# Expert weights in slots by kind: rest rows of down for two pairs in one transfer, a fourth slot for gate weights

**Trace summary.** One profiled execution on the slowest core, in us unless ns is written; L12 is line 12 of the kernel. 1 busy time (PEld: TensorE's weight loads), 2 busy tenths in 40 slices (PEclk: granted clock), 3 DMA queues, 4 the chain that ended last, 5 costly groups with the idle time before them and its releaser, 6 DMA issues.

```text
span 736.8 us, 10464 instructions
## 1 busy us (share of the span) xinstructions
PE 665.6 (90%) x3620; PEld 321.6 (44%) x3620; DVE 317.4 (43%) x841; ACT 175.2 (24%) x344; POOL 147.1 (20%) x130
## 2 busy tenths in 40 slices
PE   6777999999998785999999999999999999999872
PEld 2234555444445443444444544444444544454320
DVE  2886588888886766121311321322212122131210
ACT  1113423423523314112212121122112122122110
POOL 1103203203202201111121121122112112121111
PEclk9998999999998899899999999999999999999996
DMA  8951362121023505799999999999999999999982
GB/s 290 333 212 53 106 224 68 28 65 43 27 100 106 185 18 176 236 366 357 347 337 354 359 358 361 351 346 373 350 322 340 370 345 342 354 357 354 349 229 29
DMA packets 43018, 182.73 MB, mean 248 GB/s; under 512 B 5467, under 2 KB 5595, under 8 KB 38243
## 3 DMA queue, kind: packets, MB, share of 16 engines
q1 hardware_dynamic: 34531, 161.99, 60.8%
q0 software_dynamic: 8448, 20.21, 12.0%
HBM read 167.24 MB, written 14.94 MB: 247 GB/s over the span
## 4 chain that ended last, share of the span: by engine, by line
PE 71%; DVE 10%; DMA 8%; issue 5%; ACT 3%; SPq 1%; POOL 1%; DVEq 0%; POOLq 0%; ACTq 0%
PE bank L1572 19%; PE bank L1302 13%; PE bank L1608 10%; PE bank L1442 10%; PE bank L1458 5%; DMA out<-work,list_out 5%; PE bank L1594 3%; PE bank L1322 3%; DMA wmem<-in_wq_t 2%; PE bank L1580 2%; PE bank L1297 2%; PE bank L1559 1%; DMA out<-work 1%; DVE work L1048 1%; DVE work L951 1%
## 5 line engine op out<-in xcount | busy, mean ns | idle before, releaser
L1302 PE MATMUL bank<-wmem,work 128*120 128x512 f32 x256 | 117.3, 615 | 7.0 <-DVE wmem L979 3.2
L1572 PE MATMUL bank<-ring,work 128*64 128x352 f32 x704 | 111.4, 469 | 6.6 <-DMA ring<-in_w_up 3.6
L1253 DVE COPY work<-bank 128x256 f32<-128x256 f32 x32 | 13.6, 424 | 221.5 <-PE bank L1580 221.5
L603 POOL DMA_INDIRECT out<-work,list_out x32 | 50.7, 1586 | 288.1 <-PE bank L1559 93.2
L1572 PEld LDWEIGHTS bank<-ring,work 128*64 128x64 f32 x704 | 53.2, 139 | 66.2 <-issue 51.0
L1442 PE MATMUL bank<-wmem,work 128*120 128x352 f32 x256 | 80.7, 468 | 0.0
L1302 PEld LDWEIGHTS bank<-wmem,work 128*120 128x120 f32 x256 | 47.3, 190 | 67.6 <-issue 60.1
L1608 PE MATMUL bank<-ring,work 128*64 128x512 f32 (+1 forms) x264 | 63.3, 614 | 5.0 <-DVE work L1254 3.8
L553 POOL TENSOR_TENSOR work<-work,seen 120x480 f32<-120x480 f32 x32 | 38.2, 1228 | 144.2 <-ACT work L690 144.2
L809 ACT COPY work<-bank 128x512 f32<-128x512 f32 x32 | 18.7, 585 | 167.4 <-PE bank L1608 167.4
L1442 PEld LDWEIGHTS bank<-wmem,work 128*120 128x120 f32 x256 | 46.6, 187 | 26.3 <-issue 2.2
(11 more groups left out here) (150 smaller groups left out, 754.6 us busy)
## 6 DMA issues: line engine op xcount, KB each, us to landing
ring<-in_w_gate SPq DMA_DIRECT2D x22, 1408.0 KB, 9.4
ring<-in_w_up SPq DMA_DIRECT2D x22, 1408.0 KB, 10.3
ring<-in_w_down SPq DMA_DIRECT2D x22, 1024.0 KB, 12.2
H<-in_w_gate SPq DMA_DIRECT2D x10, 1408.0 KB, 9.3
H<-in_w_up SPq DMA_DIRECT2D x10, 1408.0 KB, 10.0
wmem<-in_w_down SPq DMA_DIRECT2D x10, 1024.0 KB, 12.2
ring<-in_w_rest SPq DMA_DIRECT2D x22, 384.0 KB, 10.0
work<-in_x SPq DMA_DIRECT2D x8, 480.0 KB, 10.5
```

Source lines behind the costliest of these rows:

```text
L603: nc.gpsimd.indirect_dma_start(out=out, out_offset=bass.IndirectOffsetOnAxis(ap=list_out[:, q:q + 1], axis=0), in_=ys[q], in_offset=None, ...
L1302: ins = pe.matmul(b[0:TILE, 0:cols], of[:, c, :], w[:, c, :], start=(c == 0), stop=(c == n - 1))
L1572: ins = pe.matmul(bank[b][CAP * h:CAP * h + CAP, 0:I], xgT[i][:, c, CAP * h:CAP * h + CAP], w[:, h, c, :], start=(c == 0), stop=(c == KH - 1))
```

**Starting point.**

| what | value |
|---|---|
| median of 3 timed runs | 742.31 us (742.22 to 747.29) |
| profiled execution | 738.69 us, its span 736.8 us |
| TensorE busy | 665.6 us (90%) |
| VectorE, ScalarE, GpSimd busy | 317.4, 175.2, 147.1 us |
| moved by the transfers | 182.73 MB, 248 GB/s on average |
| share of the chain that ended last | TensorE 71%, VectorE 10%, transfers 8% |

**Computes.**

```python
h = tokenizer(x)                                  # LN, [960, 1024] @ [1024, 512], LN
h = h + attention(layer_norm(h))                  # 16 heads, squared scores, causal within 15
h = h + ffn(layer_norm(h))
# ffn: E, K, H, I = 64, 6, 512, 352; at most CAP = 64 tokens of a sort go to one expert
scores = softmax(x @ gate_w.T); topk_w, topk_i = top_k(scores, K)
...
g = einsum('ech,ehi->eci', buf, w_gate)           # w_gate, w_up [64, 512, 352]
u = einsum('ech,ehi->eci', buf, w_up)
y = einsum('eci,eih->ech', silu(g) * u, w_down)   # w_down [64, 352, 512]
out = combine(y, topk_w) + silu(x @ sw_gate) * (x @ sw_up) @ sw_down
```

**Change tried.** Gate, up, down and rest weights get slots by kind, with depths 4, 3, 3 and 2. The rest rows of two pairs lie side by side in memory and go in one transfer of 768 KB. Room for the fourth gate slot comes from scratch that only the dense stages use, so its first piece (pair 3) is sent once the last tile's lists are made and the first two gathers have landed; the second transfer of rest rows (pairs 2 and 3) follows it. Later pieces go in the order in which slots come free: gate of pair n + 4, up of n + 3, down of n + 2, and every other time rest. Some small tensors move to other places, and VectorE does the first pair's gating ahead of two small preparations.

```diff
-        WD = 2 * len(IC) * HID
-
-        def slot_of(gate, up, down, rest):
-
-            return gate, up, down, rest
-
-        def ring_slot(t):
-            d = 2 * FULL * HID
-            return slot_of(t[:, WD:WD + GU], t[:, WD + GU:WD + 2 * GU], t[:, 0:d], t[:, d:WD])
-
-        RING = 2 * GU + WD
-        ring0 = sb("ring0", [P, RING])
+        DOWN, REST = 2 * FULL * HID, 4 * HID
+
+        ring = sb("ring", [P, 2 * DOWN + REST + 4 * GU])
+        ring_gu = ring[:, 2 * DOWN + REST:2 * DOWN + REST + 4 * GU].rearrange("p (a n) -> p a n", a=4)
...
-        s_x = carve(2, KH * TILE).rearrange("p (c q) -> p c q", c=KH)
+        zeros = ring_gu[:, 3, 0:2 * HID]
+
+        s_x = sb("s_x", [P, KH, TILE])[:, :, :]
         s_a = carve(2, SI).rearrange("p (a n) -> p a n", a=2)
         s_hT = carve(2, 2 * len(HC) * TILE).rearrange("p (c q) -> p c q", q=TILE)
         s_y = carve(2, HID)
+        ys = [carve(2, HID)]
...
+        fourth_gate = carve(2, GU)
+
+        assert KI * HID + 2 * KH * HID <= sw_end <= sw_end + DOWN + REST <= WORDS + KH * E + TILES * E
+
+        DEPTH = (4, 3, 3, 2)
...
+        w_slot = [[ring_gu[:, 0], ring_gu[:, 2], h_mem[:, 0:GU], fourth_gate],
+                  [ring_gu[:, 1], ring_gu[:, 3], h_mem[:, GU:2 * GU]],
+                  [ring[:, 0:DOWN], ring[:, DOWN:2 * DOWN], wmem[:, sw_end:sw_end + DOWN]],
+                  [ring[:, 2 * DOWN:2 * DOWN + REST], wmem[:, sw_end + DOWN:sw_end + DOWN + REST]]]
...
-        def piece(sp, i, k, pair):
-
+        def piece(sp, k, n):
+
+            to = w_slot[k][n % DEPTH[k]]
             if k < 2:
-                of = (w_gate, w_up)[k][2 * pair:2 * pair + 2].rearrange("e (p c) i -> p e (c i)", p=P)
-                to = wslot[i][k].rearrange("p (e n) -> p e n", e=2)
+                of = (w_gate, w_up)[k][2 * n:2 * n + 2].rearrange("e (p c) i -> p e (c i)", p=P)
+                to = to.rearrange("p (e n) -> p e n", e=2)
             else:
-                n = P if k == 2 else I - FULL * P
-                of, to = (w_down, w_rest)[k - 2][pair * n:pair * n + n, :], wslot[i][k][0:n]
-            sp.dma_start(to, of).then_inc(w_in[i][k], 16)
-
-        def load_pair(sp, i, pair):
-            for k in range(PIECES):
-                piece(sp, i, k, pair)
-
-        def landed(eng, k, pair):
-
-            eng.wait_ge(w_in[pair % SLOTS][k], 16 * (pair // SLOTS) + 16)
+                rows = P if k == 2 else I - FULL * P
+                of, to = (w_down, w_rest)[k - 2][n * rows:n * rows + rows, :], to[0:rows]
+            sp.dma_start(to, of).then_inc(w_in[k][n % DEPTH[k]], 16)
+
+        def landed(eng, k, n):
+
+            eng.wait_ge(w_in[k][n % DEPTH[k]], 16 * (n // DEPTH[k]) + 16)
...
-            load_pair(sp, 0, 0)
+            for k in range(PIECES):
+                piece(sp, k, 0)
...
-            load_pair(sp, 1, 1)
+            for k in range(3):
+                piece(sp, k, 1)
...
-            piece(sp, 2, 3, 2)
...
-            piece(sp, 2, 1, 2)
+            piece(sp, 1, 2)
             sp.wait_ge(sc, 3)
             sp.dma_start(table[0:TOK, HID:ROW].rearrange("(t p) e -> p t e", p=TILE), logits[:, :, :])\
                 .then_inc(score_out, 16)
-            def gate_and_up(pair):
-                done(sp, g_mm, pair - SLOTS)
-                if SLOTS < pair < EPAIRS - 1:
-                    landed(sp, 1, pair - 1)
-                piece(sp, pair % SLOTS, 0, pair)
-                done(sp, u_mm, pair - SLOTS)
-                if SLOTS + 1 < pair < EPAIRS - 1:
+
+            def gate(pair):
+                done(sp, g_mm, pair - DEPTH[0])
+                if pair > DEPTH[0]:
+                    landed(sp, 1, pair - 2)
+                piece(sp, 0, pair)
+
+            def up(pair):
+                done(sp, u_mm, pair - DEPTH[1])
+                if pair > DEPTH[1]:
                     landed(sp, 2, pair - 2)
-                piece(sp, pair % SLOTS, 1, pair)
+                piece(sp, 1, pair)
 
             def down(pair):
-                done(sp, y_mm, pair - SLOTS)
-                if SLOTS < pair < EPAIRS - 2:
-                    landed(sp, 3, pair - 1)
-                piece(sp, pair % SLOTS, 2, pair)
-                if pair < EPAIRS - 2:
-                    landed(sp, 0, pair + 1)
-                piece(sp, pair % SLOTS, 3, pair)
-
-            gate_and_up(SLOTS)
-            for pair in range(SLOTS + 1, EPAIRS):
-                gate_and_up(pair)
-                down(pair - 1)
-            down(EPAIRS - 1)
+                done(sp, y_mm, pair - DEPTH[2])
+                if pair % 2 and pair > DEPTH[2] and pair + 1 < EPAIRS:
+                    landed(sp, 3, pair // 2)
+                piece(sp, 2, pair)
+
+            def rest(two):
+                done(sp, y_mm, 2 * two - 3)
+                if 2 * two + 2 < EPAIRS:
+                    landed(sp, 0, 2 * two + 2)
+                piece(sp, 3, two)
+
+            done(sp, idx_mm, TILES - 1)
+            sp.wait_ge(x2_out, 16 * TILES)
+            sp.wait_ge(score_out, 16)
+            for q in range(2):
+                sp.wait_ge(xg_in[q], 16)
+            piece(sp, 0, 3)
+            piece(sp, 3, 1)
+            for done_pairs in range(EPAIRS - 2):
+                if done_pairs + 4 < EPAIRS:
+                    gate(done_pairs + 4)
+                if done_pairs + 3 < EPAIRS:
+                    up(done_pairs + 3)
+                if done_pairs:
+                    down(done_pairs + 2)
+                    if done_pairs % 2 == 0:
+                        rest(done_pairs // 2 + 1)
...
+            gated(0, 0, 0, True)
+            v.wait_ge(score_out, 16)
+            first_taken(0, 0)
             spare_rows()
-            first_taken(0, 0)
-            gated(0, 0, 0, True)
...
-                whole = wslot[pair % SLOTS][2].rearrange("p (e c n) -> p e c n", e=2, c=FULL)
-                rest = wslot[pair % SLOTS][3].rearrange("p (e n) -> p e n", e=2)
-                for k in (2, 3):
-                    landed(pe, k, pair)
+                whole = w_slot[2][pair % DEPTH[2]].rearrange("p (e c n) -> p e c n", e=2, c=FULL)
+                two, one = divmod(pair, 2)
+                rest = w_slot[3][two % DEPTH[3]].rearrange("p (b e n) -> p b e n", b=2, e=2)[:, one]
+                landed(pe, 2, pair)
+                landed(pe, 3, two)
...
-    g['w_rest'] = down[:, whole:].reshape(pairs, 2, inner - whole, -1).transpose(0, 2, 1, 3)\
-        .reshape(pairs * (inner - whole), -1)
+    g['w_rest'] = down[:, whole:].reshape(pairs // 2, 4, inner - whole, -1).transpose(0, 2, 1, 3)\
+        .reshape(pairs // 2 * (inner - whole), -1)
```

More of the change, by code:

```diff
@@ L99, in build @@
         X2T = sb("X2T", [P, KH, TOK])
-        logits = sb("logits", [TILE, TILES, E])
         ident = sb("ident", [P, P])
@@ L104, in build @@
         GU = 2 * KH * I
-        WD = 2 * len(IC) * HID
-        def slot_of(gate, up, down, rest):
-            return gate, up, down, rest
-        def ring_slot(t):
-            d = 2 * FULL * HID
-            return slot_of(t[:, WD:WD + GU], t[:, WD + GU:WD + 2 * GU], t[:, 0:d], t[:, d:WD])
-        RING = 2 * GU + WD
-        ring0 = sb("ring0", [P, RING])
+        DOWN, REST = 2 * FULL * HID, 4 * HID
+        ring = sb("ring", [P, 2 * DOWN + REST + 4 * GU])
+        ring_gu = ring[:, 2 * DOWN + REST:2 * DOWN + REST + 4 * GU].rearrange("p (a n) -> p a n", a=4)
         WORDS = KI * HID + 4 * KH * HID
-        wmem = sb("wmem", [P, WORDS])
+        wmem = sb("wmem", [P, WORDS + KH * E + TILES * E])
         wt = wmem[:, 0:KI * HID].rearrange("p (c n) -> p c n", c=KI)
@@ L125, in build @@
         wq, wk, wv, wo = (attn_w(i) for i in range(4))
-        assert KH * SI <= KI * HID and KH * SI + 2 * len(HC) * HID <= 3 * KH * HID
+        gt = wmem[:, WORDS:WORDS + KH * E].rearrange("p (c n) -> p c n", c=KH)
+        logits = wmem[0:TILE, WORDS + KH * E:WORDS + KH * E + TILES * E].rearrange("p (t e) -> p t e", t=TILES)
         swg = wmem[:, 0:KH * SI].rearrange("p (c n) -> p c n", c=KH)
-        swu = wmem[:, KI * HID:KI * HID + KH * SI].rearrange("p (c n) -> p c n", c=KH)
-        swd = wmem[:, KI * HID + KH * SI:KI * HID + KH * SI + 2 * len(HC) * HID]\
+        swu = wmem[:, KH * SI:2 * KH * SI].rearrange("p (c n) -> p c n", c=KH)
+        sw_end = 2 * KH * SI + 2 * len(HC) * HID
+        swd = wmem[:, 2 * KH * SI:sw_end]\
             .rearrange("p (c n) -> p c n", c=2 * len(HC))
-        gt = sb("gt", [P, KH, E])
-        ring1 = sb("ring1", [P, RING])
         work_words = {0: 0, 2: 0}
@@ L168, in build @@
         x_first = [xin, qk.rearrange("p (c q) -> p c q", c=KI), att_mem[:, 0:IN].rearrange("p (c q) -> p c q", c=KI)]
-        xT_first = [ring1[:, KI * TILE:KI * (2 * TILE + EXTRA)].rearrange("p (c q) -> p c q", c=KI),
-                    ring1[:, 0:KI * TILE].rearrange("p (c q) -> p c q", c=KI)]
+        xT_first = [ring_gu[:, 2, KI * TILE:KI * (2 * TILE + EXTRA)].rearrange("p (c q) -> p c q", c=KI),
```

(37 more changed lines are left out.)

**Predicted.** TensorE and transfers both full from about 320 to 690 us, then the weight stream limits the last pairs and a scatter chain sets the end; 742.3 - 3.8 = 738.5 us, range 733 to 744.5.

**Effect.** Slower: a run takes 0.77% more time than it did.

The kernel after took 748.66 us (median of 18 runs, 739.18 to 753.03), the kernel before 741.47 us on the same chip (median of 18, 736.53 to 747.29). The ratio is 1.0077, 95% interval 1.0049 to 1.0104: slower by about 5.7 us. The medians are of all runs, the ratio is of the runs that were not in the chip's slower state, so the two do not divide into each other. The profiled execution after took 749.44 us, its span 746.4 us.

A forecast was written before the change was run, and what follows sets the result against it.

The forecast's parts named there:

- the joining: In the full stretch, joining rest rows removes 16 transfers that were not waited for: worth nothing.
- the stretch where TensorE and the transfers are both full: About 320 to 690 us: nothing the change does there can show unless TensorE or the transfers first run ahead.
- The earlier start of the stream: Before the pairs: pair 3's gate weights go at about 295 us, some 5 us earlier; weights end about 4 us sooner.
- The worth of the gate slot: At the kernel's end: starting the weight stream earlier takes 3 to 4 us off, from 742.3 to 738.5 us.
- shorter waits for weights: In the last pairs: of TensorE's 6.5 us of waits for weights, perhaps 4 vanish.
- one shorter late scatter: In the end's scatter chain: weights ending 4 us sooner shorten one scatter by about 3 us, releasing the last sooner.
- The strongest other way: Deeper-queued weights lengthen some 30 serial scatters by 0.3 us each: some 8 us later, 750 us; slower by over 1%: 0.11.

**Why the prediction was wrong.**

The forecast was 738.5 us, 3.8 us faster. Measured was a kernel 0.77% slower (interval 0.49 to 1.04%), about 5.7 us; the medians were 748.66 us and 741.47 us.

**Main cause: the joined rest rows of down slow a stream of weights that is full.** The forecast put the joining at nothing: it removes 16 transfers that were not waited for, in the stretch where TensorE and the transfers are both full, and the forecast held that nothing the change does there could show. This is the step that failed: there the joined rows made the packets slower, and the whole stream ended later. The last packet of weights ended at 725.1 us, before at 714.9 us. With the rest rows of each pair sent alone again and all else of the change kept, the kernel took 737.71 us (ratio to before 0.9955, interval 0.9923 to 0.9986), and its last packet of weights ended at 714.5 us. With the joining kept, but the fourth gate slot, its early first transfer and the new order taken back, it took 751.42 us (1.0105, 1.0038 to 1.0173). So joining costs about 1.2% (1.0077 - 0.9955), some 9 us, with four gate slots. With three, the joining and the moved tensors together cost about 1.05%, some 8 us.

The engine time of the packets has the right size for this. Two pairs need 1024 packets of gate and up, 256 of down, and 192 single or 96 joined packets of rest rows, over 16 engines. With single rest rows and four gate slots the means were 233.4, 329.2 and 219.1 ns: 1024 x 233.4 + 256 x 329.2 + 192 x 219.1, divided by 16, gives 22.8 us. After, gate and up had 238.0 ns, and down and rest together 370.1 ns: 1024 x 238.0 + 352 x 370.1, divided by 16, gives 23.4 us. That is 0.54 us for two pairs, 8.6 us for 32. It is an estimate from one execution of each: the kernel before, which sends single rest rows too, had 234.9, 335.5 and 221.0 ns, so 23.1 us, and stands between the two here as it does in its time.

What makes the joined rest packets slow is that they go to 96 partitions. A packet of the same 8192 bytes took 313 ns on the way to 128 partitions (down, standing alone) and 517 ns to 96. With the same rest bytes on 128 partitions, in packets of 6144 bytes, each took 237 ns, 25.9 bytes per ns, and the kernel 734.21 us (ratio 0.9913, 0.9884 to 0.9943). The Trainium skill, page "SBUF — State Buffer", section "Door 1: The DMA port swizzle", says that partitions 0 to 63 reach only half of the 16 ports and that 64 to 127 reach the other half; by that rule the first 96 partitions load one half twice as much as the other. The runs agree in that 128 partitions take the cost away (237 ns in place of 517 ns); which partitions share a port no run here varied.

Single rest rows go to 96 partitions as well, and cost something in the kernel before (221 ns for 4096 bytes, 18.5 bytes per ns). Joined they cost more for each byte (517 ns for 8192 bytes, 15.8 bytes per ns), and gate and up rose from 234.9 to 238.0 ns. With two transfers back to back in place of the joined one the kernel took 741.11 us (0.9991, 0.9952 to 1.003): so the length of the packets is a part of it, as the interval lies wholly below that of the joined transfer (1.0049 to 1.0104). How much falls to the length and how much to the burst (the rest rows of two pairs at one point of the stream) stays open.

**The earlier start of the stream: right against the first pair, with a hole behind it.** The forecast said that pair 3's gate weights go some 5 us earlier. Before, they were issued at 301.56 us, 6.5 us after the first pair's rows began to be turned (295.07 us); after, at 299.94 us, 1.6 us behind that point (298.36 us): 4.9 us earlier against the first pair, though only 1.6 us by the clock of the execution, and not at 295 us as forecast. The early stretch also held a hole that the forecast left out. The wait of the queue ahead of pair 5's gate, in the kernel after between 305 and 330 us:

```profile
SPq L375 <- DMA ring<-in_w_up: 14.3, 1, 14.3
```

Between 307.61 and 322.41 us SyncE sends no weights, so the stream runs dry: the transfers were busy 0.84 between 320 and 340 us, before 1.00. With single rest rows under the same order the pause was shorter, from 307.73 to 318.98 us, and with joined rest rows on 128 partitions it was 305.93 to 317.14 us; the transfers were then busy 1.01 and 0.99 between 320 and 340 us. So under this order the length of the hole, too, went with the joined rows on 96 partitions, in one execution of each.

**The worth of the gate slot: right in size, by the run without the joining.** The forecast took 3 to 4 us off, through shorter waits for weights and one shorter late scatter. With single rest rows the kernel was 0.45% faster than before, 3.3 us (interval 0.1 to 0.8%); waits for weights fell from 7.0 to 2.1 us and a late scatter from 10.63 to 8.20 us, and the weights ended 415.9 us behind the first pair's rows in place of 419.8 us. That run also has the new order and the moved tensors, and its packets were faster than before; how much of the gain is the earlier start no run separates. The change as made never reached this, as the last rest rows landed at 723.3 us and the scatters waited for TensorE.

**The strongest other way: its time was near, its mechanism wrong.** The forecast named weights queued deeper, which make each scatter 0.3 us longer, and about 750 us. In the full stretch (340 to 690 us) scatters did grow, from 9.0 to 9.7 us in the median. But with four gate slots and single rest rows they took 9.0 us there, so the growth came with the joined rows and not with the deeper queue, and at the end it was weights that were waited for and not scatters. That the time came near is luck.

**The later start of the pairs does not decide.** The profiled execution after reached the first pair 3.3 us later than that of before, at a granted clock of 0.67 between 60 and 80 us in place of 0.83. The profiled execution with single rest rows had the same 0.67 and began its pairs 3.6 us later than before (298.64 us), yet that kernel is faster in its runs. So a later start of this size did not make that kernel slower. Whether the new places of the tensors have a part in that stretch is not settled.

**What to carry to other kernels.**

Where the DMA engines are full, count their time by packets, not by transfers: a transfer to 96 of 128 partitions can cost half again as much for each byte, and making it larger can make it worse. A busy share near one hides this; compare the megabytes moved at the same share. And take a change of two parts apart before judging it: here the joining lost 1.2%, and all else of the change together gained 0.45%.

**What was not expected of the hardware.**

Packets of the same 8192 bytes took 313 ns to 128 partitions and 517 ns to 96, in the same stretch of the same kernel. Two transfers of 4096 bytes a row at the same point of the stream were cheaper than one of 8192 bytes a row (ratio to before 0.9991 against 1.0077). With rest rows on 128 partitions their neighbours were faster too: gate and up packets took 231.1 ns in place of 238.0 ns.
